# Where the first f16 weight halves are rounded, and the order of the opening, in a gated-delta and mixture-of-experts kernel

**Profile.** One profiled execution on the slowest core, in us unless ns is written; L12 is line 12 of the kernel. 1 busy time (PEld: TensorE's weight loads), 2 busy tenths in 40 slices (PEclk: granted clock), 3 DMA queues, 4 the chain that ended last, 5 costly groups with the idle time before them and its releaser, 6 DMA issues.

```text
span 434.6 us, 11948 instructions; the slowest of 8 cores (427.4 to 434.6 us)
## 1 busy us (share of the span) xinstructions
PE 379.1 (87%) x4170; PEld 322.2 (74%) x4170; DVE 358.0 (82%) x932; ACT 333.7 (77%) x855; POOL 309.5 (71%) x340
## 2 busy tenths in 40 slices
PE   1445979798999999899999999999999999897774
PEld 1224757577888888798888888888888788686552
DVE  3599979788999899888989898989898899885333
ACT  1743657678989898889898989898989998966341
POOL 5386886685989797977988898889888764522211
PEclk9965969799999999999999999999999999998675
DMA  8979998945478776858394849475857000000000
GB/s 174 219 216 211 230 252 198 207 124 107 118 164 190 163 168 156 175 131 175 103 216 139 178 120 209 133 172 137 192 149 181 26 3 2 2 2 0 2 0 24
DMA packets 16985, 58.34 MB, mean 134 GB/s; under 512 B 1912, under 2 KB 6560, under 8 KB 12832
## 3 DMA queue, kind: packets, MB, share of 16 engines
q1 hardware_dynamic: 10144, 40.82, 31.7%
q0 software_dynamic: 6784, 16.78, 25.4%
HBM read 74.07 MB, written 0.29 MB: 171 GB/s over the span
## 4 chain that ended last, share of the span: by engine, by line
PE 46%; DVE 18%; issue 17%; ACT 11%; DMA 4%; POOL 2%; SPq 0%; ACTq 0%; DVEq 0%; POOLq 0%
PE b_shared L1507 8%; PE b_shared L1545 5%; DVE conv L1087 5%; PE b_shared L1531 5%; DMA b<-in_b 4%; PE b_shared L1519 4%; PE b_X L1714 4%; PE b_shared L1803 3%; PE b_shared L1766 2%; ACT L959 2%; ACT conv L844 2%; DVE neg_P L1166 2%; PE b_shared L1687 2%; ACT b_shared L959 2%; PE b_P L1702 2%
## 5 line engine op out<-in xcount | busy, mean ns | idle before, releaser
L1087 DVE SCALAR_TENSOR_TENSOR conv<-b_shared,conv_w,conv 128x255 f32<-128x255 f32 (+2 forms) x192 | 83.0, 475 | 12.4 <-ACT conv L844 11.7
L69 POOL TENSOR_TENSOR expert_lo<-weights_raw,expert_hi 128x512 f16<-128x512 f32 x64 | 73.8, 1158 | 10.7 <-DMA weights_raw<-in_wexp 7.0
L895 ACT CAST X_XT<-b_X 128x256 f16<-128x256 f32 x160 | 60.4, 386 | 8.1 <-PE b_X L1714 7.1
L1166 DVE TENSOR_TENSOR neg_P<-b_P,level_masks 128x128 f16<-128x128 f32 x160 | 45.4, 284 | 19.1 <-PE b_P L1702 18.5
L69 POOL TENSOR_TENSOR front_w_lo<-weights_raw,front_w_hi 128x512 f16<-128x512 f32 x48 | 57.9, 1225 | 3.8 <-DMA weights_raw<-in_wattn 3.5
L1702 PE MATMUL b_P<-X_XT,A_hi 128*128 128x64 f16 x384 | 44.0, 197 | 4.7 <-ACT X_XT L895 2.0
L755 POOL TENSOR_TENSOR E_strict_beta<-E_incl_beta,identity_beta 128x512 f32<-128x512 f32 x16 | 20.3, 1270 | 30.8 <-DVE E_incl_beta L1121 30.8
L1714 PE MATMUL b_X<-neg_P,X_XT 128*128 128x64 f16 x320 | 39.4, 196 | 2.2 <-DVE neg_P L1166 1.7
L1714 PE MATMUL b_X<-X_XT,neg_P 128*128 128x64 f16 x320 | 39.2, 194 | 0.0
L1702 PEld LDWEIGHTS b_P<-X_XT,A_hi 128*128 128x128 f16 x384 | 30.4, 103 | 10.9 <-issue 4.1
L784 POOL TENSOR_TENSOR y<-o_chunk,silu_z 128x256 f32<-128x256 f32 x16 | 11.7, 729 | 32.7 <-DVE o_chunk L1200 32.5
(11 more groups left out here) (281 smaller groups left out, 1418.7 us busy)
## 6 DMA issues: line engine op xcount, KB each, us to landing
weights_raw<-in_wattn SPq DMA_DIRECT2D x16, 1024.0 KB, 7.3
weights_raw<-in_wexp SPq DMA_DIRECT2D x16, 1024.0 KB, 8.9
expert_hi<-in_wexp POOLq DMA_DIRECT2D x16, 512.0 KB, 10.4
front_w_hi<-in_wattn POOLq DMA_DIRECT2D x16, 384.0 KB, 11.2
decay_rows<-decay_scratch SPq DMA_DIRECT2D x16, 256.0 KB, 10.7
out_w_hi<-in_wattn POOLq DMA_DIRECT2D x8, 256.0 KB, 13.8
x_other<-in_x SPq DMA_DIRECT2D x7, 256.0 KB, 13.5
small_inputs<-in_small SPq DMA_DIRECT2D x1, 265.0 KB, 3.6
```

The source lines that it names most:

```text
L69: return g.tensor_tensor(S[lo][:, slot, here], S["raw"][:, raw % RAWS, cols], S[hi][:, slot, here], ALU.subtract)
L895: a.copy(grown(XX[x.q], ch, k), grown(b_X, ch, k)).then_inc(s_X[ch], 1)
L1087: ins = v.scalar_tensor_tensor(cv[:, m, old:], src, tap_weight(S, x.j, m, tap), cv[:, m, old:], ALU.mult, ALU.add)
L1166: v.tensor_tensor(new, src, mk.unsqueeze(1).to_broadcast(wide), ALU.mult).then_inc(s_nP[ch], 1)
```

**Starting point.**

| | before |
|---|---|
| median of 3 runs | 434.57 us (433.67 to 435.59) |
| the profiled execution | 436.41 us, span 434.6 us on its slowest core |
| spans of the 8 cores | 427.4 to 434.6 us |
| TensorE busy | 379.1 us, 87% of the span |
| VectorE busy | 358.0 us, 82% |
| ScalarE busy | 333.7 us, 77% |
| GpSimd busy | 309.5 us, 71% |

**Task.**

```python
xn = _layernorm(x)
# attention: projections, 4-tap convolution, recurrence per value head
q, k, v = split(silu(conv4(xn @ W_qkv.T)));  z = xn @ W_z.T
beta = sigmoid(xn @ W_b.T)
decay = exp(-exp(A_log) * softplus(xn @ W_a.T + dt_bias))
...
def step(state, inp):
    q_t, k_t, v_t, b_t, d_t = inp
    state = state * d_t[..., None, None]
    Sk = jnp.einsum('bhi,bhij->bhj', k_t, state)
    delta = (v_t - Sk) * b_t[..., None]
    state = state + jnp.einsum('bhi,bhj->bhij', k_t, delta)
    o = jnp.einsum('bhi,bhij->bhj', q_t, state)
    return (state, o)
y = o * silu(z);  s = (y * rsqrt(mean(y * y) + 1e-06) * norm_w) @ W_out.T
# experts
wgt, idx = top_k(softmax(_gelu(xn @ rw1) @ rw2), 2)
Ye = _gelu(xn @ w1[e] + b1[e]) @ w2[e] + b2[e]   # for every expert e
...
return x + s * _silu(ffn)
```

**Modification.** Nothing in the arithmetic changes. Six things are placed anew:

- The high halves of head 0, expert half 0 and head 1 are no longer loaded by GpSimd's queue (four DMAs); ScalarE rounds them from the raw tile, twelve copies of 128x512.
- Raw tile 0 comes in two DMAs, front (768 KB) and output part (256 KB), with `cw` and `b1` between, each with a semaphore of its own.
- GpSimd's three large memsets wait for the small weights' split.
- The softplus and decay part and the prefix scan (`decay_logs`, `decays`) leave the lead-in and stand in the second pass, behind `own_exp` and `own_choice`; the transposes to columns and their copies follow in the second pass too.
- `own_probs`, `b1_lo`, `own_gelu` and `b1_gelu` change place within a pass.
- Head 1's rounding stands behind `decay_logs` on ScalarE.

```diff
 def sync(sp):
-        sp.dma_start(S["raw"][:, 0], A["wattn"][0]).then_inc(S["s_raw"][0], 16)
-        for n, to in (("cw", S["cw"]), ("b1", S["b1"])):
-            sp.dma_start(to[:], A[n]).then_inc(S["s_c2"], 16)
+        sp.dma_start(S["raw"][:, 0, 0:FW], A["wattn"][0][:, 0:FW]).then_inc(S["s_raw"][0], 16)
+        sp.dma_start(S["cw"][:], A["cw"]).then_inc(S["s_cw"], 16)
+        sp.dma_start(S["b1"][:], A["b1"]).then_inc(S["s_b1"], 16)
+        sp.dma_start(S["raw"][:, 0, FW:HW], A["wattn"][0][:, FW:HW]).then_inc(s_ro, 16)
         sp.dma_start(S["raw"][:, 1], A["wexp"][0]).then_inc(S["s_raw"][1], 16)
 def gpsimd(pool):
-        g.dma_start(S["fh"][:, 0], A["wattn"][0][:, 0:FW]).then_inc(S["s_fhd"][0], 16)
         rstd_of(slice(0, NT), 0)
-        g.dma_start(S["eh"][:, 0], A["wexp"][0]).then_inc(S["s_ehd"][0], 16)
-        g.dma_start(S["fh"][:, 1], A["wattn"][1][:, 0:FW]).then_inc(S["s_fhd"][1], 16)
-        g.dma_start(S["oh"][:, 0:2], A["wattn"][0:2, :, FW:HW].rearrange("h p w -> p h w")).then_inc(S["s_ohd"], 16)
+        pool.wait_ge(s_sw, 3)
         g.memset(S["accf"][:], 0.0).then_inc(s_cst, 1)
...
-        for k in range(FRONT):
+        for k in range(HPARTS):
+            pool.wait_ge(S["s_hi"], k + 1)
             low_half(g, S, "head", 0, k).then_inc(S["s_hlo"], 1)
         for k in range(EPARTS):
+            pool.wait_ge(S["s_hi"], HPARTS + k + 1)
             low_half(g, S, "expert", 0, k).then_inc(S["s_elo"], 1)
 def scalar(act):
         a.copy(xh[:]...).then_inc(s_xh, 1)
+        act.wait_ge(S["s_raw"][0], 16)
+        for k in range(FRONT):
+            high_half(a, S, "head", 0, k).then_inc(S["s_hi"], 1)
         a.copy(ab[:], pab[:]).then_inc(s_abc, 1)
...
+        act.wait_ge(s_ro, 16)
+        for k in range(FRONT, HPARTS):
+            high_half(a, S, "head", 0, k).then_inc(S["s_hi"], 1)
+        act.wait_ge(S["s_raw"][1], 16)
+        for k in range(EPARTS):
+            high_half(a, S, "expert", 0, k).then_inc(S["s_hi"], 1)
 # ScalarE, order of a pass
-                at_lag(0, b1_gelu)
                 at_lag(1, newest, 0)
+                at_lag(1, own_gelu)
+                at_lag(1, b1_gelu)
-                at_lag(1, own_gelu)
                 at_lag(1, newest, 1)
                 at_lag(1, own_exp)
+                at_lag(1, decay_logs)
+                at_lag(1, second_head_hi)
 # VectorE, order of a pass
+                at_lag(1, b1_lo)
+                at_lag(1, own_probs)
                 at_lag(1, conv, 1, 2)
                 at_lag(1, conv, 1, 1)
-                at_lag(1, own_probs)
                 at_lag(1, conv, 1, 0)
                 at_lag(1, own_choice)
+                at_lag(1, decay_sums)
-                at_lag(1, b1_lo)
                 at_lag(1, own_gates)
+                at_lag(1, columns)
                 at_lag(1, bias_sum)
-                at_lag(0, columns)
 # TensorE, order of a pass
                 at_lag(1, bias_only)
                 at_lag(1, qk_to_tokens)
+                at_lag(1, to_columns)
                 at_lag(0, project_qk)
                 at_lag(0, own_router)
-                at_lag(0, to_columns)
 # new function
+def high_half(a, S, kind, i, part):
+    raw, hi, lo = weight_part(S, kind, i, part)
+    return a.copy(hi, raw)
```

More of the change, by code:

```diff
@@ L48 @@
 Step = namedtuple("Step", "j p q")
-Lead = namedtuple("Lead", "sync gpsimd scalar vector tensor columns level_masks to_columns s_v")
+Lead = namedtuple("Lead", "sync gpsimd scalar vector tensor decay_logs decays columns level_masks to_columns s_v")
 def tap_weight(S, j, m, tap):
@@ L54, in tap_weight, with weight_part @@
     return S["cw"][:, n:n + 1]
-def low_half(g, S, kind, i, part):
+def weight_part(S, kind, i, part):
     cols = slice(part * PART, (part + 1) * PART)
@@ L68, in low_half @@
         here = slice(0, OW)
-    return g.tensor_tensor(S[lo][:, slot, here], S["raw"][:, raw % RAWS, cols], S[hi][:, slot, here], ALU.subtract)
+    return S["raw"][:, raw % RAWS, cols], S[hi][:, slot, here], S[lo][:, slot, here]
+def low_half(g, S, kind, i, part):
+    raw, hi, lo = weight_part(S, kind, i, part)
+    return g.tensor_tensor(lo, raw, hi, ALU.subtract)
+def high_half(a, S, kind, i, part):
+    raw, hi, lo = weight_part(S, kind, i, part)
+    return a.copy(hi, raw)
 def other_rows(sp, A, S, i, NT):
@@ L119, in lead_in @@
     s_nm = sem("level_masks_loaded")
+    s_ro = sem("first_out_weights_loaded")
     s_cst = sem("constants_set")
@@ L125, in lead_in @@
     s_sw = sem("small_weights_split")
-    s_tr = sem("xn_transposed")
+    s_pe = sem("opening_products")
     s_xh = sem("xn_hi_written")
     s_xl = sem("xn_lo_written")
-    s_ab = sem("ab_in_psum")
     s_abc = sem("ab_copied")
@@ L132, in lead_in @@
     s_v = sem("decay_vector_step")
-    s_gt = sem("gin_beta_transposed")
     s_dst = S["s_dst"]
@@ L174, in gpsimd @@
         g.memset(S["nP"][:].rearrange("p k u t -> p (k u t)").bitcast(F32), 0.0).then_inc(s_cst, 1)
-        pool.wait_ge(S["s_raw"][0], 16)
-        pool.wait_ge(S["s_fhd"][0], 16)
-        for k in range(FRONT):
+        for k in range(HPARTS):
+            pool.wait_ge(S["s_hi"], k + 1)
             low_half(g, S, "head", 0, k).then_inc(S["s_hlo"], 1)
-        pool.wait_ge(S["s_raw"][1], 16)
-        pool.wait_ge(S["s_ehd"][0], 16)
         for k in range(EPARTS):
+            pool.wait_ge(S["s_hi"], HPARTS + k + 1)
             low_half(g, S, "expert", 0, k).then_inc(S["s_elo"], 1)
@@ L185, in scalar @@
         a = nc.scalar
-        act.wait_ge(s_tr, 1)
+        act.wait_ge(s_pe, 1)
         a.copy(xh[:].rearrange("p k (t c) -> p t k c", t=NT), pt[:]).then_inc(s_xh, 1)
-        act.wait_ge(s_ab, 1)
+        act.wait_ge(S["s_raw"][0], 16)
+        for k in range(FRONT):
+            high_half(a, S, "head", 0, k).then_inc(S["s_hi"], 1)
+        act.wait_ge(s_pe, 2)
         a.copy(ab[:], pab[:]).then_inc(s_abc, 1)
@@ L196, in scalar, with decay_logs @@
         a.activation(erow[32:64, :], ab[32:64, :], ACT.Exp, scale=-1.0).then_inc(s_a, 1)
+        act.wait_ge(s_ro, 16)
[4 more added lines that the diff above has]
+            high_half(a, S, "expert", 0, k).then_inc(S["s_hi"], 1)
+    def decay_logs(act):
+        a = nc.scalar
         act.wait_ge(s_a, 4)
@@ L252, in vector, with decays @@
         decay(dve, v.reciprocal(gb[32:64, :], erow[32:64, :]))
+    def decays(dve):
+        v = nc.vector
         dve.wait_ge(s_a, 5)
@@ L262, in columns @@
     def columns(dve):
-        dve.wait_ge(s_gt, 1)
+        dve.wait_ge(s_pe, 3)
         decay(dve, nc.vector.tensor_copy(S["col"][:], pgt))
@@ L277, in to_columns @@
             last = nc.tensor.transpose(pgt[:, t, :], gb[:, t * P:(t + 1) * P], ident[0:W2, 0:W2])
-        last.then_inc(s_gt, 1)
+        last.then_inc(s_pe, 1)
     def tensor(pe):
@@ L287, in tensor @@
                 last = nc.tensor.transpose(pt[:, t, k, :], xn[:, t, k * P:(k + 1) * P], ident[:])
-        last.then_inc(s_tr, 1)
+        last.then_inc(s_pe, 1)
         pe.wait_ge(s_xl, 1)
@@ L293, in tensor @@
                 last = mm(pab[:], w[:, k * W2:(k + 1) * W2], x[:, k, :], start=(n == 0 and k == 0), stop=(n == 2 and k == KH - 1))
-        last.then_inc(s_ab, 1)
-    return Lead(sync, gpsimd, scalar, vector, tensor, columns, level_masks, to_columns, s_v)
+        last.then_inc(s_pe, 1)
+    return Lead(sync, gpsimd, scalar, vector, tensor, decay_logs, decays, columns, level_masks, to_columns, s_v)
 def main_phase(nc, A, S, NB, NHK, lead):
@@ L724, in head_lo @@
                         pool.wait_ge(s_raw_w[2 * h % RAWS], 16 * (2 * h // RAWS + 1))
-                        pool.wait_ge(s_fhd[h % 2], 16 * (h // 2 + 1))
-                    if part == HPARTS - 1:
-                        pool.wait_ge(s_ohd, 16 * (h // 2 + 1))
+                    if h == 1:
+                        pool.wait_ge(S["s_hi"], HPARTS + EPARTS + part + 1)
+                    elif part == 0:
+                        pool.wait_ge(s_fhd[h % 2], 16 * (h // 2))
+                    elif part == HPARTS - 1:
+                        pool.wait_ge(s_ohd, 16 * (h // 2))
                     low_half(g, S, "head", h, part).then_inc(s_hlo, 1)
@@ L735, in expert_lo @@
                         pool.wait_ge(s_raw_w[(2 * t + 1) % RAWS], 16 * ((2 * t + 1) // RAWS + 1))
-                        pool.wait_ge(s_ehd[t % 2], 16 * (t // 2 + 1))
+                        pool.wait_ge(s_ehd[t % 2], 16 * ((t + 1) // 2))
                     low_half(g, S, "expert", t, part).then_inc(s_elo, 1)
@@ L808, in _ @@
             lead.gpsimd(pool)
-            pool.wait_ge(S["s_ohd"], 16)
-            for k in range(FRONT, HPARTS):
-                low_half(g, S, "head", 0, k).then_inc(s_hlo, 1)
             def step(at_lag):
@@ L970, in b1_gelu @@
                 if x.j == 0:
+                    act.wait_ge(S["s_b1"], 16)
                     a.activation(gb1[:], S["b1"][:], ACT.Gelu).then_inc(s_gb, 1)
@@ L993, in own_gelu, with decay_logs, second_head_hi @@
```

(20 more changed lines are left out.)

**Predicted.** TensorE bounds the kernel from about 60 us, so the second pass's projection start counts: 3.5 us sooner, 5 less routing, 4.5 more chain, 1 to 2 less DMA waiting, about 5.5 to 6 less: 429 us, between 425 and 433.5.

**Outcome.** The edit saved 1.1% of the run time.

| | before | after |
|---|---|---|
| median of 5 runs | 434.57 us | 430.09 us |
| ratio of the runs, 95% interval | | 0.9885 (0.9844 to 0.9925) |
| span of the slowest core, by the trace shown | 434.6 us | 427.7 us |
| second pass's first projection starts | 38.94 us | 35.51 us |
| choice of experts on VectorE, first sum to last comparison | 27.96 to 36.92 us | 23.84 to 25.45 us |

One of the five runs after, 470.05 us, had four cores at a granted clock near 0.79 and is left out of the ratio. The median fell by 4.5 us, 1.0%; the ratio says 1.15%. The table's last two rows are of the slowest core in each trace.

The account below looks back on a forecast made before the run.

Parts of the forecast that it names:

- a shift of the opening carries to the end: TensorE bounds the kernel from about 60 us, so a sooner second-pass projection, before at about 38.9 us, should shift the end.
- without the casting loads the raw tiles come near 9 and 15 us: Opening: raw head 0 at about 9 us instead of 13.46, raw expert 0 at about 15 instead of 23.85.
- GpSimd's subtractions slow VectorE's small operations: VectorE's routing between the passes: comparisons take 2.44 and 3.63 us instead of 0.18 by contention; up to 5 us go.
- the new chain costs 4.5 us: Choice, decay sum, table load and exponential, three roundings and subtractions put the second pass's projection some 4.5 us further behind the choice.
- One to two us from fewer DMA waits between 39 and 60 us: Busy stretch of 39 to 60 us: 1 to 2 us less waiting on DMA.
- The forecast way to lose: Comparisons stay slow, raw tiles land little sooner, the 4.5 us chain is paid in full: about 437 us; chance of slower 0.07.

**Why the prediction was right, and where two of its terms were off.**

The prediction was 429 us, the measurement 430.09 us; direction and range held. The main cause of the 4.5 us is that GpSimd makes the first expert's low half 7.6 us sooner (subtractions from 16.26 us instead of 23.85) and so is done with it before VectorE chooses the experts; the choice comes sooner and, with GpSimd idle beside it, is 1.61 us long instead of 8.96 on the core shown, the slowest of its run (1.6 on every core, against 2.2 to 9.0 before). That brings the second pass's projection from 38.94 to 35.51 us and the sum of bias columns, which stands right ahead of each pass's projection on VectorE (the bias sum), from 60.03 to 55.26 us in the third pass. How much of the 4.5 us each of these steps gave was not measured by itself. It takes both halves of the change. The roundings and the split transfer alone, in the old order, gave a ratio of 0.999 (0.9953 to 1.0027); the new order alone, with the casting loads kept, gave 1.0142 (1.0099 to 1.0186); together they gave 0.9885 (0.9844 to 0.9925).

- **That a shift of the opening carries to the end** held: the last bias sum came 5.0 us sooner, the median 4.5 us.
- **That without the casting loads the raw tiles come near 9 and 15 us** held: head 0's front landed at 9.98 us and expert 0's tile at 13.9 us. The first projection starts at 14.16 us instead of 16.92 (13.5 was forecast), VectorE's convolutions at 18.01 us instead of 21.63. The sooner projection is 2.8 of these 3.6 us; the rest is ScalarE's order, which the prediction didn't name. In the kernel before, ScalarE did the decay part and the gelu of expert bias `b` ahead of its first convolution, and on the core shown waited 1.21 us for `b`, which landed at 20.20 us. With the decay part and that gelu left ahead, and the casting loads gone, expert 0's rounding starts at 18.89 us instead of 14.97 and the convolutions at 23.79 us. VectorE's own small operations of the opening were slowed too: an add on 32x256 and a cast of 128x512 took 1.14 and 1.27 us beside head 0's subtractions, against 0.34 and 0.43 us with GpSimd idle before, and the first of them stands in the chain ahead of expert 0's rounding.
- **That GpSimd's subtractions slow VectorE's small operations** held, and was shown by two kernels that differ only in when GpSimd may start on head 1: free to start, the choice took 3.98 us, held back 1.60 us. The term was too small: up to 5 us were forecast, 7.35 us went on the core shown (the median core took 7.4 us before, so 5.8 went there). A short choice is not by itself a short kernel: the one of the two with the 3.98 us choice, in which head 1's high halves came by DMA and ScalarE had 2.2 us less to do, took 430.5 us, as the changed kernel did. Part of it only moved: the gates behind the choice, 1.8 us before, take 5.1 us after (27.44 to 32.54 us), because GpSimd subtracts there now; VectorE is then ahead of ScalarE, so this costs nothing. The Trainium skill, "SBUF — State Buffer", section "SBUF: two separate sides", says that VectorE and GpSimd share one pair of ports, taken as an exclusive lock, for which a VectorE operation with two SBUF inputs competes with a GpSimd operation that reads SBUF. By that rule the traces agree: the routing's two-input operations took 0.51 to 3.63 us beside the subtractions, 0.16 to 0.18 us with GpSimd idle, and one-input reductions among them stayed at 0.17 us. A copy of 32x2 with a single input, 3.20 us, and the add and the cast of the opening would fall under the same section's other case, an operation in a two-port mode, which no run here can show.
- **That the new chain costs 4.5 us** is the step that failed. From the end of the choice to the projection it was 2.02 us before and is 10.06 us after, 8.0 us more. The prediction let the projection wait for head 1's low halves, but these are done at 31.88 us. The projection waits instead for the stages ahead of it on TensorE, and through them for ScalarE's fixed order: exponential, four roundings (2.2 us), gelu's table, two gelus, a cast, silu's table, silu, until 33.08 us, then the transposes and column copies. Leaving the four roundings out of ScalarE, with GpSimd held, brought the second pass's bias sum from 35.29 to 33.65 us, which confirms it.
- **One to two us from fewer DMA waits between 39 and 60 us** is about the size found: the gain grows from 3.4 us at the second pass to 4.8 us at the third. GpSimd's wait of 3.47 us for expert 1's high half is gone (2.1 to 4.7 us on the eight cores before, none after), and so, but for 0.2 us on one core, is VectorE's wait for the decay rows, which five of the eight cores had (0.3 to 1.8 us). As means of the eight cores the gain grows from 3.4 to 5.3 us. That these waits are what gave it wasn't isolated.

Two terms missed in opposite directions on the core shown, 2.4 us too little gained and 3.5 us too little paid, so the sum came out close by luck as much as by reading. (The terms as they stand add up to 5 to 6 us less, not 5.5 to 6; 4.5 were measured.) What limited the gain further was also measured: with ScalarE relieved of head 1's roundings and GpSimd held back until the choice was done, the second pass's bias sum came 1.6 us sooner than in the changed kernel, but the third's 1.2 us later, and the kernel took 432.2 us. It waited there for the load of the decay rows, which takes 19 us in full DMA engines. It takes as long in the changed kernel, but is issued 1.6 us sooner and lands just in time. The idle DMA time between 20 and 28 us hardly matters to the changed kernel by the traces: with the raw loads issued at 16 and 20 us the bias sums came 0.3 us sooner and the ratio was 0.9863 (0.9802 to 0.9925). Whether the relieved kernel would keep its 1.6 us with the raw loads issued that early was not run.

The forecast way to lose, about 437 us or 2.4 us more than before if the comparisons stayed slow and the tiles late, is what the new order with the casting loads kept came to, only with 5.6 us (ratio 1.0142, 441.7 us against 436.1). There the decays stood in SyncE's queue ahead of expert 1's raw tile, which GpSimd then waited 4.68 us for, and that was not in the forecast; with the store of the decays moved behind the loads the ratio was worse still, 1.0263 (1.0206 to 1.032).

**What to carry to other kernels.**

When a stage is moved behind another, follow each engine's fixed order from the new place up to the next thing the bound engine waits for, not only the data that the moved stage makes; here the price was ScalarE's whole row of table loads and activations. Before a VectorE stage of many tiny two-input operations, look at what GpSimd does meanwhile: with GpSimd held back the stage took 1.60 us instead of 3.98. But look at what the hold moves as well: there the DMA loads behind it came later, and the kernel lost 1.7 us. When a stage's duration is read from one core, look at the others: this one took 2.2 to 9.0 us. And test the halves of a compound change apart before crediting one: here each alone gave nothing or a loss.

**What the runs showed of the hardware.**

- One VectorE copy of 32x2 elements took 3.20 us (in the new order with the casting loads kept) and one two-input operation of 128x16 3.63 us (in the kernel before) beside GpSimd's subtractions of 1.15 us; with GpSimd idle the same two took 0.16 and 0.17 us. The longest are thus as long as about three subtractions, not one; during the copy GpSimd subtracted for about 2.0 us and issued loads for about 1.2 us.
- A 32 KB store landed 1.5 us after its issue when it went out ahead of the loads in half-idle DMA engines (busy share 0.47 from 24 to 28 us), and 17.68 us after it when 2.25 MB of loads had been issued on the same queue in the 2.7 us before.
- ScalarE reloaded a table (1.28 us) at each step from exponential to logarithm and back to exponential: at 22.40 and 24.13 us in the changed kernel.
- TensorE's granted clock is 0.50, its level of 1.2 GHz, from 28.5 to 39 us both before and after, behind a stretch in which it stood idle (23.6 to 28.5 us before, granted clock 0.73 on average; 20.3 to 24.0 us after, 0.79). In both, the second pass's first matmuls take 0.63 us a pair for 3.8 us before they fall to 0.38. Starting the second pass sooner didn't change that.
